# Dividing both heads of an attention pair at once, in the first place of the next slot

### What does this kernel compute?

```python
xn = _layernorm(x)                                   # x: (8, 512, 128)
q, k, v = (einsum('ntc,hdc->nhtd', xn, w) for w in (w_q, w_k, w_v))   # 16 heads of 64
a = softmax(causal(einsum('nhtd,nhsd->nhts', q, k) / 8))
y = einsum('nhts,nhsd->nthd', a, v).reshape(n, t, -1)
s = einsum('btd,dm->btm', xn, Win) + bin_
g = einsum('btmh,mh->btm', relu(s[..., None] * W1 + b1), W2) + b2
out = x + y @ w_o + einsum('btm,md->btd', g, Wout) + bout
```

### What does the change do?

Both heads share one PSUM tensor of two banks. `y_norm` is called once for a pair, in place 0 of the next slot, with one reciprocal and one product over both heads. The semaphores `pv_done` and `y32_done` count pairs instead of heads, and `pv` waits once in a slot, ahead of head 0.

```diff
-        y_bank = [pb("y0"), pb("y1")]
+        y_both = ctx.enter_context(nc.psum_tensor("y", [P, 2, 512], f32))
 ...
             def p_high(g, p, c):
-                    act.wait_ge(pv_done, 2 * (g - 1))
+                    act.wait_ge(pv_done, g - 1)
 ...
             def y_high(g, p):
-                act.wait_ge(y32_done, 2 * g + 2)
+                act.wait_ge(y32_done, g + 1)
 ...
-            def y_norm(g, p, h):
-                src, b = y_bank[h][:, 0:TT * VW].rearrange("p (i d) -> p i d", d=VW), p % 2
-                dve.wait_ge(pv_done, 2 * g + h + 1)
+            def y_norm(g, p):
+                b = p % 2
+                src = y_both[:, :, 0:TT * VW].rearrange("p h (i d) -> p h i d", d=VW)
+                dve.wait_ge(pv_done, g + 1)
                 if positive(g - 1):
                     dve.wait_ge(y_lo_done, g - 1)
-                V.reciprocal(rden[:, h, :], src[:, :, D]).then_inc(rden_done, 1)
-                dve.wait_ge(rden_done, 2 * g + h + 1)
-                V.tensor_tensor(y32[:, b, :, h * D:(h + 1) * D], src[:, :, 0:D],
-                                rden[:, h, :].unsqueeze(2).broadcast_to([P, TT, D]), ALU.mult).then_inc(y32_done, 1)
+                V.reciprocal(rden[:, :, :], src[:, :, :, D]).then_inc(rden_done, 1)
+                dve.wait_ge(rden_done, g + 1)
+                V.tensor_tensor(y32[:, b].rearrange("p i (h d) -> p h i d", h=2), src[:, :, :, 0:D],
+                                rden[:, :, :].unsqueeze(3).broadcast_to([P, 2, TT, D]), ALU.mult).then_inc(y32_done, 1)
 ...
                         if c == 0 and not (first and slot == 0):
-                            y_norm(PAIRS * n + slot - 1, slot - 1, 1)
-                        if c == 4:
-                            y_norm(PAIRS * n + slot, slot, 0)
+                            y_norm(PAIRS * n + slot - 1, slot - 1)
 ...
             def epilogue():
-                y_norm(PAIRS * NB - 1, PAIRS - 1, 1)
+                y_norm(PAIRS * NB - 1, PAIRS - 1)
 ...
             def pv(n, first, g, p, part):
-                    if i == 0 and positive(2 * g + h - 1):
-                        pe.wait_ge(y32_done, 2 * g + h - 1)
+                    if i == 0 and h == 0 and positive(g):
+                        pe.wait_ge(y32_done, g)
 ...
-                    o = y_bank[h][:, i * VW:i * VW + VW]
+                    o = y_both[:, h, i * VW:i * VW + VW]
 ...
-                    if (i, j) == (TT - 1, TT - 1):
+                    if (h, i, j) == (1, TT - 1, TT - 1):
                         last.then_inc(pv_done, 1)
```

### What does the profiler show before the change?

How to read it: one execution, slowest core, us unless ns; L and a number is a source line. 1 busy time by engine, 2 the same in 40 slices (tenths; PEclk the granted TensorE clock), 3 DMA queues, 4 the chain that set the end, 5 groups by cost and what they waited for, 6 DMA issues and landing times.

```text
span 723.5 us, 24902 instructions
## 1 busy us (share of the span) xinstructions
PE 649.6 (90%) x8080; PEld 451.6 (62%) x8080; DVE 630.7 (87%) x1437; ACT 566.1 (78%) x1107; POOL 477.5 (66%) x521
## 2 busy tenths in 40 slices
PE   3468999999998999899998999989998999999794
PEld 1135676667665776577766666657765677667562
DVE  5678999989997999889998999979998999998852
ACT  3238898879886897779987799768987799788870
POOL 3003787758874697647876498737976587756982
PEclk9679999999999999999999999999999999999996
DMA  8431333234332332333333243314322342334100
GB/s 236 94 85 45 90 86 84 69 75 104 90 80 57 88 97 65 80 76 83 79 89 83 59 98 89 90 47 104 89 66 71 89 102 67 73 85 103 46 2 15
DMA packets 67607, 58.50 MB, mean 81 GB/s; under 512 B 8608, under 2 KB 67104, under 8 KB 67488
## 3 DMA queue, kind: packets, MB, share of 16 engines
q1 hardware_dynamic: 67488, 56.91, 32.7%
HBM read 4.32 MB, written 2.10 MB: 9 GB/s over the span
## 4 chain that ended last, share of the span: by engine, by line
PE 54%; DVE 14%; SPq 11%; issue 10%; DMA 7%; ACT 2%; POOL 2%; DVEq 1%; POOLq 0%; ACTq 0%
PE job L745 16%; PE score L745 13%; PE approx L745 10%; PE y L745 9%; DMA stack<-qk 7%; SPq L327 3%; PE job L783 3%; SPq L326 3%; DVE mx L644 3%; DVE qk L615 2%; DVE p_lo L666 2%; SPq L328 2%; DVE mx L650 2%; SPq L298 1%; DVE v_lo L609 1%
## 5 line engine op out<-in xcount | busy, mean ns | idle before, releaser
L396 POOL TENSOR_TENSOR p_lo<-p,p_hi 128x512 f16<-128x512 f32 x192 | 232.4, 1217 | 75.9 <-ACT p_hi L492 75.9
L485 ACT ACTIVATE p<-score 128x512 f32<-128x512 f32 x320 | 190.3, 595 | 91.7 <-PE score L745 85.3
L745 PE MATMUL score<-stack 128*128 128x512 f16 (+7 forms) x1024 | 224.3, 303 | 13.4 <-issue 12.9
L492 ACT ACTIVATE p_hi<-p 128x512 f16<-128x512 f32 x320 | 201.0, 628 | 1.1
L403 POOL TENSOR_TENSOR y_lo<-y,y_hi 128x512 f16<-128x512 f32 x64 | 81.9, 1279 | 120.7 <-ACT y_hi L500 120.5
L745 PE MATMUL approx<-stack 128*128 128x512 f16 (+3 forms) x512 | 136.1, 307 | 20.1 <-DMA stack<-qk 17.6
L745 PE MATMUL y<-v_hi,p_hi 128*128 128x65 f16 x1280 | 150.9, 195 | 3.4 <-POOL p_lo L396 1.6
L745 PE MATMUL y<-v_lo,p_hi 128*128 128x64 f16 x1280 | 150.8, 194 | 0.0
L745 PE MATMUL y<-v_hi,p_lo 128*128 128x65 f16 x1280 | 150.5, 194 | 0.0
L745 PEld LDWEIGHTS y<-v_hi,p_hi 128*128 128x128 f16 x1280 | 120.2, 98 | 19.4 <-issue 6.6
L666 DVE TENSOR_TENSOR p_lo<-p,p_hi 128x512 f16<-128x512 f32 x128 | 117.4, 917 | 5.0 <-ACT p_hi L492 5.0
(11 more groups left out here) (85 smaller groups left out, 1249.3 us busy)
## 6 DMA issues: line engine op xcount, KB each, us to landing
stack<-qk SPq DMA_DIRECT2D x384, 128.0 KB, 2.4
xs<-x_dram SPq DMA_DIRECT2D x8, 256.0 KB, 5.7
out_dram<-res SPq DMA_DIRECT2D x8, 256.0 KB, 2.4
stack<-mrow SPq DMA_DIRECT2D x64, 2.0 KB
w_raw<-wqT_dram SPq DMA_DIRECT2D x1, 512.0 KB, 3.7
w_raw<-wkT_dram SPq DMA_DIRECT2D x1, 512.0 KB, 6.1
w_raw<-wvT_dram SPq DMA_DIRECT2D x1, 512.0 KB, 6.9
w_raw<-wo_dram SPq DMA_DIRECT2D x1, 512.0 KB, 8.4
```

What stands on the lines that cost most here:

```text
L396: pool.tensor_tensor(p_lo[:, p % 2, s], p32[:, p % 2, s], p_hi[:, p % 2, s], ALU.subtract).then_inc(p_lo_pool, 1)
L485: nc.scalar.activation(p32[:, p % 2, c * 512:(c + 1) * 512], score_bank[(CH * p + c) % 2][:, :], ACT.Exp, scale=SCALE).then_inc(exp_done, 1)
L492: nc.scalar.activation(p_hi[:, p % 2, c * 512:(c + 1) * 512], p32[:, p % 2, c * 512:(c + 1) * 512], ACT.Copy).then_inc(p_hi_done, 1)
L745: return nc.tensor.matmul(o, l, r, start=start, stop=stop)
```

### How long did it take before?

| | before |
|---|---|
| time, median of 3 | 726.97 us |
| span of the profiled execution | 723.5 us |
| mean granted TensorE clock | 0.966 |
| PE busy | 649.6 us (90%) |
| DVE busy | 630.7 us (87%) |
| ACT busy | 566.1 us (78%) |
| POOL busy | 477.5 us (66%) |

### Did it help?

The edit cost 16.4% of the run time.

The changed kernel takes 843.29 us, the median of 5 runs (840.42 to 852.33), against 726.97 us before (also of 5 runs, 719.25 to 729.73). The ratio is 1.164 with a 95% interval from 1.156 to 1.172: about 116 us slower. The profiled execution is the slowest of the five, 852.33 us with a span of 850.5 us; its mean granted clock is 0.919, that of the others 0.930 to 0.936.

The account below looks back on a forecast made before the run. The prediction took TensorE to set the pace in mid-kernel, busy 10.00 of 10.00 us. It summed 727 us before + 90 us of stands - 15 us of other waits = 802 us, range 772 to 838.

Parts of the forecast that it names:

- such a wait: First y product of each slot: TensorE waits until VectorE, after copying mrow, has divided both heads of the pair before.
- VectorE's saving lies off the path: VectorE's division: merging saves 0.33 us a pair, 21 us in all, without shortening the time, since VectorE has room.
- The rival by which the stands cost nothing and the saving comes off: TensorE's lead is mostly slack given back in later VectorE waits; 21 us come off, about 708 us; chance of faster 0.03.
- A stand of about 1.4 us at 63 boundaries, 90 us in all: Head of each slot: TensorE stands about 1.4 us before the first y product, about 90 us over 63 boundaries.
- more: Slot boundaries where VectorE is late reading the slot before: TensorE stands longer than about 1.4 us; no size given.
- 15 us of other waits taken away: During TensorE's stands VectorE and ScalarE catch up, taking away perhaps 15 us of waits TensorE has now.
- The granted clock, kept out of the sum: After a stand in every slot the granted clock could fall and push the time past 840 us; no separate term.

### Why was the prediction wrong in size, and right in its cause?

**The main cause.** TensorE, which sets the pace, now stands ahead of the first product of probabilities and v in every slot, until VectorE has divided both heads of the pair before. In the profiled executions this is 113.5 us in 63 stands, where it was 0.2 us. With that wait alone put into the kernel before, and nothing merged or moved, it took 813.7 us against 723.6; with the merged division moved ahead in VectorE's order the changed kernel took 761.7, and with it at the end of the slot before 738.7. What costs most is where in VectorE's order the division stands. That the cost is such a wait was forecast.

**That VectorE's saving lies off the path: held, as nearly as the runs show.** The prediction put it at 21 us, worth nothing. The groups show 19.7 us less work on the division, and the kernel became slower. Where the merged division stands at the end of the slot before, the saving is there too and the kernel is still not faster than before (738.7 against 723.3 us). The rival by which the stands cost nothing and the saving comes off (given as 708 us; 727 - 21 is 706) did not occur.

**A stand of about 1.4 us at 63 boundaries, 90 us in all: the count held, the size did not.** The mean is 1.80 us and the sum 113.5 us. The 1.4 us came from one boundary, and it was a special one: the edge of the loop over sequences. TensorE had just stood there and ran at the lower clock, and VectorE had been idle for 2.98 us, so that it took up its copy of the turned maxima (mrow) as soon as TensorE's transposition was done. In the kernel before, around that boundary at 307.58 us (length, busy us (instructions) of PE, PEld, DVE, ACT, POOL; clock; DMA share; GB/s):

```profile
304.00:306.00 2.00, 0.62 (x4) 0.36 (x5) 1.03 (x2) 0.00 (x0) 1.42 (x2) 1.00 0.05 12
306.00:308.00 2.00, 2.00 (x12) 0.72 (x9) 0.00 (x0) 1.34 (x3) 0.00 (x0) 0.53 0.00 0
```

In the changed kernel the boundaries of this kind do have stands of 1.36 us, just what was read there. But only 6 of the 62 mrow copies in the slots found VectorE waiting for the transposition. At the others it was still making the low half of the probabilities (0.6 to 0.9 us), or, in the second slot of six of the sequences, had been held up by the layer norm of the next, with stands of 2.45 us; only then came mrow and the division. The prediction named this ("more") and gave it no time; it is worth some 24 us (113.5 against 90), of which the last two boundaries of the kernel, with 2.7 and 3.9 us, have some 4. The trace of the kernel before showed it already: from the end of the transposition to the start of the mrow copy it was 0.16 us at the boundary that was read and 0.43 us on average. In the changed kernel it was 0.58 us. The test is the order: with the division ahead of the low half and of mrow the stands fell to 53.3 us.

**15 us of other waits taken away: about right.** All idle time of TensorE grew by 94.1 us with 113.5 us of stands, so other waits shrank by 19.4 us.

**The granted clock, kept out of the sum: this step failed.** The prediction had it only as a way past 840 us, outside its range. The clock fell in the profiled executions from 0.966 to 0.919, and TensorE's busy time for the same 8080 matmuls rose by 32.9 us. With the stands filled by 295 matmuls of no use the wait was nearly as long (1.68 us from the end of the transposition to the first y product, against 1.75, on average over the slots that have one), the clock was 0.965 and the kernel took 809.5 us instead of 843.3. The Trainium skill, on the page "TensorE: Matmul & The Clock Gate", section "HAM oscillation — how this bites in real kernels", describes waits between bursts of matmuls that send the engine back to its lower level, burst after burst. The trace of the changed kernel agrees in kind, but its waits are shorter than the 3 to 5 us of the example in the Trainium skill: stands of 1.79 to 2.45 us are followed by spells at 0.50 in some slots, and not in others with the same stand. Which of them are, no run here explains.

**The sum again, with measured terms.** 723.5 + 113.5 - 19.4 + 32.9 = 850.5 us, the span of the profiled execution; it is the slowest of the five, and the median of 843.3 us belongs to runs with a clock some 0.01 to 0.02 higher. The range ended at 838 us. What carried the time past it are two terms: VectorE's lateness, some 24 us, which the sum left at nothing, and the clock, about 33 us, which it left out.

**Merging's own share.** In this place the merged form is worse than two small ones: with both divisions moved there but not merged, the kernel took 808.1 us, 35 us less than merged. The first product has to wait for 0.19 + 0.69 us of division instead of 0.17 + 0.43.

The wait cannot simply be left out, since a new product overwrites the sums that VectorE still reads. The Trainium skill states on the page "PSUM — Partial Sum Buffer", section "PSUM bank collisions raise a hardware error", that two engines may not be in one bank (of the same partitions) at the same time. No run here shows it.

### What carries over to other kernels?

Read a division (or any read that frees a buffer) by the moment when the pacing engine wants the buffer back, not by its own length: 20 us were saved on an engine with room, and 116 us lost by freeing both banks too late. To size a new wait, look at several boundaries and at how late the releasing engine is there, with everything that stands ahead of the release in its order; a boundary where that engine was itself idle gives a value near the least (1.36 us here, with a mean of 1.80), not the usual one, and the edge of a loop is such a place. And where TensorE will stand once a slot, add what the clock does afterwards: here it was about a quarter of the loss (32.9 of 127.0 us between the profiled executions).

### What did the hardware show that was not expected?

- The granted clock fell after some stands and not after others of the same length: in the same slot of two sequences a stand of 2.00 us was followed by full clock in one and by a spell at 0.50 in the other, and that slot then took 12.79 us instead of 11.24. From 100 to 760 us every spell began within 1.3 us after the end of a stand of 1.79 to 2.45 us, or at the loop's edge, where TensorE had stood twice.
- Matmuls with no use made the changed kernel faster: 295 more of them, 843.3 to 809.5 us.
- On VectorE the product of 128x512 from PSUM takes 692 ns and that of 128x256 425 ns, so merging two saves 158 ns (2 x 425 - 692), and merging two reciprocals of 168 ns into one of 186 saves 150 ns.
- The list of waits can name the wrong engine where two end within 0.1 us: 15 of 63 stands were given to GpSimd, whose instruction ended 0.04 or 0.05 us after the division and was not needed yet. The first y product started 0.14 or 0.15 us after the division's end in all 63.
